# Token-major first stage and gradients as 64x64 products in a test-time-training vision kernel

**Profiler page.** How to read it: one execution, slowest core, us unless ns; L and a number is a source line. 1 busy time by engine, 2 the same in 40 slices (tenths; PEclk the granted TensorE clock), 3 DMA queues, 4 the chain that set the end, 5 groups by cost and what they waited for, 6 DMA issues and landing times.

```text
span 310.3 us, 7819 instructions; the slowest of 8 cores (305.9 to 310.3 us)
## 1 busy us (share of the span) xinstructions
PE 271.1 (87%) x3184; PEld 169.0 (54%) x3184; DVE 207.1 (67%) x497; ACT 180.9 (58%) x347; POOL 43.0 (14%) x65
## 2 busy tenths in 40 slices
PE   2699587999999999988779789998988896999996
PEld 2134134667666766763567455555546563676673
DVE  2233846877888878865899858664655777565662
ACT  1199967777766777248747245667765454433440
POOL 8000210000000000023020011023320212030222
PEclk9999959999999999999968779999999999799999
DMA  6999400000000000000000000000000430143000
GB/s 155 235 310 188 88 1 5 2 4 2 2 4 2 4 5 2 3 2 0 0 3 0 0 0 3 0 2 0 2 2 18 116 79 0 31 113 95 2 15 12
DMA packets 6995, 11.72 MB, mean 38 GB/s; under 512 B 3056, under 2 KB 5776, under 8 KB 6832
## 3 DMA queue, kind: packets, MB, share of 16 engines
q1 hardware_dynamic: 6960, 11.23, 15.2%
HBM read 10.77 MB, written 0.45 MB: 36 GB/s over the span
## 4 chain that ended last, share of the span: by engine, by line
PE 66%; DVE 14%; ACT 8%; issue 6%; DMA 3%; POOL 1%; SPq 1%; DVEq 0%; ACTq 0%
PE P L738 12%; PE P L1175 9%; PE P L791 8%; PE P L781 8%; PE P L1042 5%; PE P L732 3%; DMA x1f<-in_patches 3%; PE P L1095 3%; PE P L1188 3%; PE P L1082 3%; PE P L1200 2%; PE P L717 2%; ACT pt L1459 2%; DVE sq L1790 2%; PE P L805 1%
## 5 line engine op out<-in xcount | busy, mean ns | idle before, releaser
L1517 ACT ACTIVATE su<-P 128x448 f32<-128x448 f32 (+3 forms) x48 | 23.8, 499 | 38.5 <-PE P L1175 32.4
L1175 PE MATMUL P<-xm,wmh 128*128 128x448 f32 (+3 forms) x96 | 35.9, 376 | 4.6 <-DVE hh L1935 4.3
L1459 ACT ACTIVATE pt<-P 112x672 f32<-112x672 f32 (+3 forms) x44 | 27.2, 644 | 19.6 <-PE P L1082 19.0
L1175 PE MATMUL P<-xm,wml 128*128 128x448 f32 (+3 forms) x96 | 33.0, 346 | 0.0
L1935 DVE TENSOR_TENSOR hh<-su,P 128x448 f32<-128x448 f32 (+3 forms) x48 | 26.3, 560 | 9.7 <-ACT su L1517 8.6
L1260 ACT ACTIVATE si<-P,fraw 128x512 f32<-128x512 f32 (+1 forms) x26 | 17.6, 676 | 24.0 <-PE P L732 23.9
L1042 PE MATMUL P<-kx,qx 128*112 128x336 f32 (+4 forms) x80 | 27.6, 393 | 4.3 <-DVE mx L1790 2.2
L791 PEld LDWEIGHTS P<-dz_rows,xs_rows 128*128 128x128 f32 x192 | 22.4, 191 | 9.1 <-DVE dz_rows L1643 9.1
L1175 PEld LDWEIGHTS P<-xm,wmh 128*128 128x128 f32 (+1 forms) x96 | 17.9, 186 | 14.0 <-DVE hh L1935 7.5
L1082 PE MATMUL P<-qx,kx 128*112 128x336 f32 (+2 forms) x88 | 22.1, 346 | 3.5 <-ACT pt L1459 1.9
L791 PE MATMUL P<-dz_rows,xs_rows 128*128 128x128 f32 x192 | 24.9, 282 | 0.2 <-DVE dz_rows L1643 0.2
(11 more groups left out here) (230 smaller groups left out, 603.8 us busy)
## 6 DMA issues: line engine op xcount, KB each, us to landing
pt<-wts_rows SPq DMA_DIRECT2D x16, 112.0 KB, 2.9
x1f<-in_patches SPq DMA_DIRECT2D x2, 768.0 KB, 13.2
mraw<-in_w SPq DMA_DIRECT2D x2, 724.0 KB, 20.3
pt<-wts_rows SPq DMA_DIRECT2D x16, 84.0 KB, 2.7
x1f<-in_patches SPq DMA_DIRECT2D x1, 832.0 KB, 16.4
con<-in_con SPq DMA_DIRECT2D x1, 734.5 KB, 15.9
rope<-in_rope SPq DMA_DIRECT2D x1, 588.0 KB, 16.2
x1f<-in_patches SPq DMA_DIRECT2D x1, 512.0 KB, 10.0
```

Of the source, the lines that this page charges most:

```text
L1175: last = mm(P[0:m, b + n % 2, 0:width(c)], w[:, o:o + m], xm[j][:, tok_cols(c)], start=(w is wmh), stop=(w is wml))
L1459: nc.scalar.activation(pt[0:TP, (11 * i + n) % 2, 2 * hp:2 * hp + 2, q0:q1], P[0:TP, b:b + 2, unread:unread + q1 - q0], ACT.Exp, scale=flo ...
L1517: nc.scalar.activation(su[0:r, n % 2, 0:w], P[0:r, 2 + n % 2, 0:w], ACT.Silu).then_inc(S["silu_done"], 1)
```

**Starting point.**

| what | value |
|---|---|
| median of the runs | 311.25 us |
| the three runs | 309.28, 311.25, 312.87 us |
| the profiled execution's span | 310.3 us |
| TensorE busy over the span | 271.1 us (87%) |
| VectorE / ScalarE / POOL busy | 207.1 / 180.9 / 43.0 us |
| DMA | 11.72 MB |

**Reference program.**

```python
h = einsum('bnk,dk->bnd', patches, W) + b              # tokens, 64 features
x = layernorm(h)
keys, values, queries = x @ Wk, x @ Wv, x @ Wq
alr = sigmoid(x @ Wlr + blr) * 0.1                      # learning rate of each token
def _lmm(Ws, bs, x):
    for i in range(2):
        x = x + silu(x @ Ws[i] + bs[i])
    return x
def loss_fn(Ws, bs):
    per_tok = mean((_lmm(Ws, bs, keys) - values) ** 2, axis=-1)
    return sum(per_tok * alr)
gWs, gbs = grad(loss_fn)(Ws, bs)                        # summed over all 16 images
nWs, nbs = adamw_step(Ws, gWs), adamw_step(bs, gbs)
h = h + _lmm(nWs, nbs, queries)
h = h + attention_and_experts(layernorm(h))             # rmsnorm, rope, causal attention, top 2 of 8
```

**Change tried.** The first stage uses the patches as the stationary operand, so its products come out with the tokens on the partitions (64 at a time) and one extra column, the learning-rate logit. The bias is added by a bf16 product of ones with the bias split in three parts. VectorE sums the squares of each token, so ScalarE's logarithm and exponential have 8 numbers a partition; VectorE scales the rows into x_rows, TensorE turns them, and ScalarE saves them as x1f. The loads are reordered: the patch weights first, then patches, and the other first-pass weights and the own images behind them. In the loop the tokens are not turned any more; POOL multiplies the token rows by the learning rate, VectorE the silu rows, and ScalarE saves the gradients' rows without a factor. The gradients are 64x64 and 64x128 products (only the blocks that are needed), which stay in PSUM over all groups, in two banks for the two halves of the 128 tokens; VectorE adds the two once at the end. The order of TensorE's work in the loop is new, and the layers' gradients of a group are used up to two groups later. The diff, cut to its core:

```diff
-        B_DZ, B_Z1, B_KMV, B_Z2, B_DA, B_XS = 0, 2, 3, 4, 5, 6
-        GRAD_AT = BANK // 2
+        B_ROWS, B_Z1, B_KMV, B_Z2, B_DA, B_GRAD = 0, 2, 3, 4, 5, 6
...
+        SLOTS = 3
+        B_TURN = 2 * SLOTS
...
-            for dst, src in FIRST_LOADS:
-                sp.dma_start(dst, src).then_inc(S["loaded"], 16)
+            sp.dma_start(early_w[:], A["ew"]).then_inc(S["early_in"], 16)
             for k in range(PATCH_LOADS):
                 a, b = load_columns(k)
                 sp.dma_start(x1f[:, a:b], A["patches"][:, a:b]).then_inc(S[f"patch_in{k}"], 16)
-                if k == 1:
-                    sp.dma_start(tokw[:], A["tokw"]).then_inc(S["own_in"], 16)
-                    sp.dma_start(own[0:D, :], A["own"]).then_inc(S["own_in"], 16)
+                if k == PATCH_LOADS - 2:
+                    for dst, src in OWN_LOADS:
+                        sp.dma_start(dst, src).then_inc(S["own_in"], 16)
+                    for dst, src in FIRST_LOADS:
+                        sp.dma_start(dst, src).then_inc(S["loaded"], 16)
...
+                pool.wait_ge(S["x1f_ready"], g + 1)
+                pool.wait_ge(S["alr_ready"], 1)
+                t, n = 2 * GROUP_AT[g] // CHUNK, 2 * GROUP_W[g] // CHUNK
+                block_rows = x_rows[:, t:t + n, 2:D + 2]
+                nc.gpsimd.tensor_tensor(block_rows, block_rows, alr_rows[:, t:t + n].unsqueeze(2).broadcast_to([128, n, D]),
+                                        ALU.mult).then_inc(S["x_weighted"], 1)
...
-            def variances(g):
-                pe.wait_ge(S["hsq_ready"], g + 1)
...
-                same_half(4 + g % 4, lambda r: con[r, C_MEAN + r.start:C_MEAN + r.stop], hsq[g % 2][:, 0:GROUP_W[g]], g, True,
-                          True).then_inc(S["var_ps"], 1)
...
+                for k, r in enumerate(halves):
+                    for c in halves:
+                        mm(P[c, b + k, 0:m * ROW], bias_ones[r, :], bias_rows[r, 0:m, :], start=True, stop=False)
+                for j in range(m):
+                    for k, r in enumerate(halves):
+                        for c in halves:
+                            at = GROUP_AT[g] + j * CHUNK
+                            last = mm(P[c, b + k, j * ROW:(j + 1) * ROW], x1f[r, at + c.start:at + c.stop], w_row[r, 0, :],
+                                      start=False, stop=j == m - 1)
+                last.then_inc(S["hc_ps"], 1)
+            def to_features(g):
+                pe.wait_ge(S["x_rows_ready"], g + 1)
+                if g >= 1:
+                    pe.wait_ge(S["x1f_ready"], g)
+                m, t = GROUP_W[g] // CHUNK, 2 * GROUP_AT[g] // CHUNK
+                for j in range(m):
+                    for k, r in enumerate(halves):
+                        for n, c in enumerate(halves):
+                            last = mm(P[r, B_TURN + n, j * D:(j + 1) * D], x_rows[c, t + k * m + j, 1:ROW],
+                                      early_w[c, E_ID:E_ID + D], start=True, stop=True)
+                last.then_inc(S["x1f_ps"], 1)
...
             centred(0)
+            centred(1)
             for g in range(GROUPS):
-                if g + 1 < GROUPS:
-                    centred(g + 1)
-                if g == 0:
-                    pe.wait_ge(S["fw_ready"], 1)
-                variances(g)
-                if OWN_FROM <= g < OWN_FROM + OWN:
-                    own_tokens(g - OWN_FROM)
+                if g + 2 == OWN_FROM:
+                    own_tokens()
+                if g + 2 == FOLD_FROM:
+                    folded_weights()
+                if g + 2 < GROUPS:
+                    centred(g + 2)
+                to_features(g)
...
-            def gradient(g, rows, first, last, tiles, opens, closes):
+            def gradient(g, part):
                 pe.wait_ge(S["dz_saved"], 2 * g + 2)
-                pe.wait_ge(S["xs_saved"], 2 * g + 2)
-                for t in tiles:
-                    ins = mm(P[:, B_DZ, GRAD_AT:GRAD_AT + 2 * D], xs_rows[g % 2][:, t, :], rows[:, t, :],
-                             start=opens and t == first, stop=closes and t == last)
-                return ins
-            def whole_gradient(g):
-                n = 2 * GROUP_W[g] // CHUNK
-                gradient(g, dz_rows, 0, n - 1, range(n), True, True).then_inc(S["grad_ps"], 1)
+                pe.wait_ge(S["s1_saved"], g + 1)
+                pe.wait_ge(S["x_weighted"], g + 1)
+                at, n = 2 * GROUP_AT[g] // CHUNK, 2 * GROUP_W[g] // CHUNK
+                dz = dz_rows[g % 2]
+                for t in range(part * n // 2, (part + 1) * n // 2):
+                    opens, closes = g == 0 and t == 0, g == GROUPS - 1 and t == n - 1
+                    x_half, s_half = halves[t % 2], halves[1 - t % 2]
+                    for k, c in enumerate(halves):
+                        mm(P[x_half, B_GRAD + k, 0:2 * D], x_rows[c, at + t, 2:D + 2], dz[c, t, :], start=opens, stop=closes)
+                    for k, c in enumerate(halves):
+                        last = mm(P[s_half, B_GRAD + k, 2 * D:3 * D], s1_rows[g % 3][c, t, :], dz[c, t, D:2 * D],
+                                  start=opens, stop=closes)
+                if part:
+                    last.then_inc(S["grad_ps"], 1)
...
+            def pair_error(g):
+                pe.wait_ge(S["curve1"], 3 * g + 1)
+                if g >= 1:
+                    pe.wait_ge(S["kmv_used"], g)
+                other_half(B_KMV, w_kmv, x1f[:, cols_of(g)], g, True, False).then_inc(S["early_ps"], 1)
+                pe.wait_ge(S["early_ps"], 2 * g + 1)
+                same_half(B_Z2, lambda r: w_w1[r, :], si1[g % 2][:, 0:GROUP_W[g]], g, False, True).then_inc(S["z2_ps"], 1)
+            def handed_back(g):
+                pe.wait_ge(S["dz2_ready"], g + 1)
+                if g >= 1:
+                    pe.wait_ge(S["dsum_ready"], g)
+                same_half(B_DA, lambda r: w_w1t[r, :], dz2f[:, 0:GROUP_W[g]], g, True, True).then_inc(S["da_ps"], 1)
+            def layer1(g):
+                if g >= 1:
+                    pe.wait_ge(S["curve1"], 3 * g - 1)
+                other_half(B_Z1, w_z1, x1f[:, cols_of(g)], g, True, True).then_inc(S["z1_ps"], 1)
+            def layer2_tokens(g):
+                if g >= 1:
+                    pe.wait_ge(S["curve2"], 3 * g - 1)
+                other_half(B_Z2, w_kw1, x1f[:, cols_of(g)], g, True, False).then_inc(S["early_ps"], 1)
+            def error_silu(g):
+                pe.wait_ge(S["early_ps"], 2 * g + 2)
+                same_half(B_KMV, own_half, si1[g % 2][:, 0:GROUP_W[g]], g, False, True).then_inc(S["kmv_ps"], 1)
+            def turn_dz2(g):
+                if g < GROUPS - 1:
+                    pe.wait_ge(S["s1_saved"], g + 2)
+                else:
+                    pe.wait_ge(S["dz_saved"], 2 * g)
+                to_rows(dz2f, g, (B_ROWS + 1, B_ROWS), 0, own_half, "dz_turned")
+            def turn_dz1(g):
+                pe.wait_ge(S["dz1_ready"], g + 1)
+                pe.wait_ge(S["dz_saved"], 2 * g + 1)
+                to_rows(dz1f, g, (B_ROWS + 1, B_ROWS), 0, own_half, "dz_turned")
+            def turn_s1(g):
+                if g >= 2:
+                    pe.wait_ge(S["dz_saved"], 2 * g - 2)
+                to_rows(si1[g % 2], g, (B_ROWS + 1, B_ROWS), 0, own_half, "s1_turned")
...
+            layer1(0)
+            layer2_tokens(0)
             for g in range(GROUPS):
+                pair_error(g)
+                turn_s1(g)
+                if g + 1 < GROUPS:
+                    layer1(g + 1)
                 if g >= 1:
+                    handed_back(g - 1)
+                if g == 2:
+                    pe.wait_ge(S["xt_saved"], 2)
+                if g >= 2:
+                    gradient(g - 2, 0)
                 if g >= 1:
+                    turn_dz2(g - 1)
+                if g + 1 < GROUPS:
+                    layer2_tokens(g + 1)
+                error_silu(g)
+                if g >= 2:
+                    gradient(g - 2, 1)
                 if g >= 1:
+                    turn_dz1(g - 1)
                 if g == 0:
                     pe.wait_ge(S["own_ready"], OWN)
                     transposes(lambda t: x1_pair[:, t, :, :].rearrange("p i f -> p (i f)"), 128, XT_BANK, S["xt_ps"])
+            end = GROUPS - 1
+            pe.wait_ge(S["later_loaded"], 16 * len(LATER_LOADS))
+            pe.wait_ge(S["curve1"], 3 * end + 2)
+            by_image(QUERY_BANK[0], lambda r: wq_pair[r, r], xt, 0).then_inc(S["query_ps"], 1)
+            handed_back(end)
+            turn_dz2(end)
+            gradient(end - 1, 0)
+            turn_dz1(end)
+            gradient(end - 1, 1)
+            gradient(end, 0)
+            gradient(end, 1)
...
+            def rows_saved(g, first, n):
+                act.wait_ge(S["dz_turned"], n)
+                if g >= 2:
+                    act.wait_ge(S["grad_ps"], g - 1)
+                w, m = GROUP_W[g], GROUP_W[g] // CHUNK
```

(141 more changed lines are left out.)

310 lines of the change are left out of this document (133 added, 177 removed).

**Effect.** The edit cost 4.4% of the run time.

The kernel became slower: 325.23 us (median of 6 runs, 323.89 to 326.1) against 311.78 us, a ratio of 1.0445 (95% interval 1.04 to 1.049). The forecast was 300 us, in 293 to 307. In some executions of each of these kernels the cores of one die run at a lower granted clock and some per cent longer; the ratios, and the medians of the last two experiments, leave such executions out.

The account below looks back on a forecast made before the run. It took TensorE to bound the loop, and patch loading, then ScalarE, the first stage. 311.25 - 7 (loop) - 4 (first product) + 1.4 (added steps) was given as 300.6, rounded to 300 us for some of the loop-start gap; range 293 to 307.

Parts of the forecast that it names:

- The pace stays near 1.9 us a group: First stage: after the first product, the pace per group stays near 1.9 us, so no gain there.
- 1 us at its end: End of the first stage: the last group's turn and copy cost 1 us before the loop may start.
- The first product at 8.5 us instead of 12.7, for 4 us: Start of the first stage: patch weights and one patch group load ahead of the constants, saving 4 us.
- The loop at 6.0 us a group, about 7 us saved: Loop: one turn leaves TensorE and gradients get shorter; 6.0 us a group instead of 6.6, 12 groups save about 7 us.
- The feared round trip through the single pair of banks: Loop, in the slower case: each group a round trip between TensorE, VectorE and ScalarE of 7.3 us; slower by over 1%: 0.06.
- POOL's 13 weighings lie beside the loop: Loop: POOL's 13 weighings run beside it, with no time added for them in the sum.
- One more step after the loop, 0.4 us: End of the loop: one more dependent VectorE step, costing 0.4 us.
- The sum itself: Whole kernel: 311.25 - 7 (loop) - 4 (first product) + 1.4 (stage end and loop end), given as 300.6 us.
- The strongest rival in the forecast, 316 us: Whole kernel: loop round trips of 7.3 us, first stage bound by VectorE at 2.2 us a group; slower by over 1%: 0.06.

Follow-up runs that it names:

- the last two experiments: Against the kernel with bulk loads held back: added products of constants ahead of each group's turn, 317.6 us; own images' variance moved after the last group, 314.6 us.

**Why the prediction was wrong.**

The kernel became slower (325.23 us against 311.78) because of its first stage, and the main single cause there is something that no sum of durations holds: TensorE stood still because its own instructions arrived late, behind the loads that filled the DMA engines. It stalled in the middle of equal products for 1.6 to 3.6 us and again for 4.2 to 6.3 us on all 8 cores. With the 3.3 MB of loads for the second part held back, and nothing else changed, the second stall was gone, the loop's first product came at 49.8 us instead of 58.6, and the kernel took 318.63 us instead of 325.23: 6.6 of the 13.4 us lost. When group 6's products were put ahead of the own images', the stall stayed at its place in the queue and hit another instruction. The trace's DMA records name what came late: each stall ends 1.3 to 1.6 us after a 16 KB packet of the queue "instruction" has landed, and the second of these packets began at 24.9 to 26.6 us, but at 20.0 to 20.9 us with the bulk loads held back. The new stage gives TensorE 135 matmul records in 4 us where the old one gave it 40 in 10, so it came to the end of what it had at 16 to 17 us; in the old kernel the first such packet began only at 27.9 to 32.4 us, and no such stall followed.

Point by point:

- **"The pace stays near 1.9 us a group", first stage without gain or loss but for 1 us at its end: this step failed.** It was worked out from busy times, two passes of ScalarE at 0.68 us and two of VectorE near 0.75, and these were even a little shorter (0.60, 0.59, 0.69 and 0.69 us). But the stage from first product to loop took 49.3 us where it had taken 26.6. Of that excess the second stall and what followed from it are close to 9 us by the median of the cores (58.6 to 49.8). VectorE's work for the own images, ten instructions in its queue, is the next part: moved behind the last group, it made the kernel about 4 us faster again (314.6 us). With both away, and with TensorE at its upper level, a group without other work in it still took 2.06 us while no engine was busy for more than 7 of 10 us; in the old stage it took 1.82. So the pace is not set by the busiest engine. In the new stage TensorE, ScalarE and VectorE hand each group round in a ring: products, squares, sums, the tiny passes, scaled rows, and then products again, which need a slot that the scaling has freed. That the ring's latency sets those 2.06 us is argued from this idle time, not shown by a run of its own. The 1 us at the end was too small as well: from the last group's first product to the loop it took 7.8 us (50.61 to 58.44) against 4.8 before (34.54 to 39.30).
- **The first product at 8.5 us instead of 12.7, for 4 us: the time was nearly right (9.16), the gain too large.** In the old kernel the first group's product already ran at 9.80 us, and what waited until 12.74 was the second group's, which now runs at 10.24. So 0.6 to 2.5 us were gained there, and lost again by the first stall at 16 us.
- **TensorE's clock** stood nowhere in the forecast. After the stalls the granted clock was 0.50 (on core 1 already from 20 us, after the first one), and a group's bias and token products went from 0.76 to 1.30 us. With the second stall away it was 1.00 from 24 to 32 us on core 2, which ran the own images' products in 3.17 us; six of the eight cores took about 3 us for them, and two 5.49. What the clock alone is worth stays open: added products that held the level up (the loop's first product took 1.08 us instead of 1.97) left the kernel at 317.6 us against 318.63, but they cost TensorE time and brought a new stall of 2.66 us on the slowest core.
- **The loop at 6.0 us a group, about 7 us saved: the direction and the mechanism right, the term too small.** A group took 5.57 us instead of 6.6, and the loop became 10.9 us shorter (about 10 by the medians of the cores). The feared round trip through the single pair of banks, 7.3 us a group, did not come about; TensorE is busy for 10.00 of 10.00 us.
- **"POOL's 13 weighings lie beside the loop": wrong in size, though it changed no sign.** They ran from 64.42 to 80.43 us and slowed VectorE there (below). From 69.39 to 76.19 us a group took 6.8 us where a later one took 5.57. This was seen in the trace and not tried.
- **One more step after the loop, 0.4 us: right for the step.** TensorE's wait for the summed gradients went from 0.44 to 0.95 us. But what follows is longer too, by 3.5 us on the example cores and 1.2 by the medians, which the forecast put at nothing. TensorE is at its lower level again there, 0.66 in 140 to 150 us where the same work had 1.00; that this is the reason was not tried.
- **The sum itself had a slip:** 311.25 - 7 - 4 + 1.4 is 301.65, not 300.6. It is small beside the 25 us by which the forecast missed.

The strongest rival in the forecast, 316 us, named a first stage bound by VectorE at 2.2 us a group. The time lay beyond even that, by the stalls that it did not hold. The pace that was left without them, 2.06 us, is not far from its figure, but by luck: VectorE was busy for 5.11 of 10 us there and bound nothing. Another suspect, the PSUM slots that the own images take from the groups, was tried and cleared: with the groups' slots kept the kernel took 325.34 us.

Not settled: with the bulk loads held back and the own images' variance late the kernel is still 1.1% slower than before, and the loop still starts 8 to 9 us later than it did. The first stall and the ring of three engines remain in it; neither was measured alone. Spacing out the patches took the first stall away, but it made the own images' data late, and the two effects were not told apart (317.42 us).

**What to carry to other kernels.**

Splitting a few wide products into many small ones costs more than array time: ask where the engine's instructions come from at that moment, and keep bulk loads that nobody needs yet out of that stretch. A gap in the middle of equal instructions, at the same place of the queue on every core, with the DMA engines full, is the sign; the DMA records confirm it when a packet of the queue "instruction" lands just before the gap ends; and one wait ahead of those loads is the test. And when a stage becomes a ring of engines, cost it by the latency of one turn of the ring as well as by the busiest engine, and count every foreign instruction in each queue: moving ten of them on VectorE was worth about 4 us here. The part on latency is argued from idle time, not shown alone.

**What the runs showed of the hardware.**

**VectorE beside POOL.** Thirteen POOL products of 128x512 elements took 16.0 us in all, early in the loop. In that time VectorE's instructions with both inputs in SBUF took 0.74 to 1.53 us, and those with one input in PSUM kept their 0.67 to 0.69. The timeline of VectorE on core 1 of the changed kernel, with the same slope (u from t and si1m) before, within and after POOL's work of 64.42 to 80.43 us:

```profile
63.69 0.69 DVE L1751 SCALAR_TENSOR_TENSOR u<-t,si1m 128x512 f32<-128x512 f32 x1 [6.80 <-ACT si1m L1416]
...
69.39 1.52 DVE L1751 SCALAR_TENSOR_TENSOR u<-t,si1m 128x512 f32<-128x512 f32 x1 [0.52 <-ACT si1m L1416]
70.84 0.68 DVE L1766 TENSOR_TENSOR s_rows<-P,alr_rows 128x512 f32<-128x512 f32 x1
...
82.28 0.68 DVE L1751 SCALAR_TENSOR_TENSOR u<-t,si1m 128x512 f32<-128x512 f32 x1
```

The Trainium skill, page "SBUF — State Buffer", section "SBUF: two separate sides", describes a pair of ports shared by VectorE and POOL that an instruction takes whole: a VectorE instruction with two SBUF inputs waits for a POOL one that reads SBUF, and the other way round. The trace agrees: 1.52 us against 0.69 for the same instruction, and the PSUM readers unharmed.

**Instructions that come late.** The stalls took 3.16 and 4.41 us on core 1, up to 6.3 us on others, with DMA shares of 1.03 to 1.07. They stood behind 438 and 691 weight loads and products on all 8 cores, 256 records apart with the semaphore records counted, and each ended 1.3 to 1.6 us after a 16 KB packet of the queue "instruction" had landed. With a DMA share of 0.00 to 0.04 there was none at the second place. In the loop, where such a packet began about every 250 records and the DMA share was 0.02, TensorE was busy for 10.00 of 10.00 us.

**The clock after a stall.** On core 1 the granted clock was 1.00 in 16 to 20 us, 0.51 in 20 to 24 us, behind the first stall, and 0.50 through the second. TensorE then ran 27 of the own images' products in 5.12 us; on core 2 of the kernel without the second stall all 28 took 3.17 us. On the row of 28 to 32 us TensorE counts as busy for 4.00 of 4.00 us at 0.50: a full busy share says nothing of the level.
